# A selective-scan block between two quantised feed-forward layers: x quantiser, f_n and the norms' arithmetic moved in the order of four engines

## The diff under test

AHEAD_STATES loses (1, 1), whose dA goes to PSUM; dA for (3, 0) and (4, 0) is written at the end of the iteration ahead, and dA for (4, 1) behind the gates. f_n is written two tiles at a time between the evacuations of gate and up, in place of the head of ScalarE's order. The maxima, the scales and the two rounding instructions of the x quantiser stand later in the iteration on VectorE, with GpSimd's two products, ScalarE's magnitude and the transposes. Of the layer norms GpSimd keeps the power -0.5; adding eps and the shift -mean * rstd are VectorE instructions between scans, and the statistics of f come before scan (5, 1). The h quantiser's last product stands ahead of the previous iteration's last hC. The lines left out drop the two constant tiles and two semaphores.

```diff
@@ -40,7 +40,7 @@
     NC = NS // CN
     GC = 2
     NG = NC // GC
-    AHEAD_STATES = [(1, 1), (2, 0), (2, 1), (3, 0), (4, 0)]
+    AHEAD_STATES = [(2, 0), (2, 1), (3, 0), (4, 0)]
     BANK_STATES = [(c, j) for c in range(NC) for j in range(CN) if (c, j) not in AHEAD_STATES]
     RING = 4
     AHEAD = 5
...
@@ -328,21 +326,13 @@
             pool.wait_ge(S["ident_z"], 1)
             nc.gpsimd.affine_select(out=ident[:], in_=ident[:], compare_op=ALU.not_equal, fill=1.0, base=0,
                                     pattern=[[-1, P]], channel_multiplier=1).then_inc(S["ident_ok"], 1)
-            for t, v in ((minus_half, -0.5), (minus_one, -1.0), (eps, EPS)):
-                nc.gpsimd.memset(t[:], v).then_inc(S["half_ok"], 1)
+            nc.gpsimd.memset(minus_half[:], -0.5).then_inc(S["half_ok"], 1)
             nc.gpsimd.memset(nT[:, 0:TAPS - 1], 0.0).then_inc(S["zeros"], 1)
-            pool.wait_ge(S["half_ok"], 3)
-
-            def layer_norm(mv, rs, sh, a, b, name, n):
-
-                pool.wait_ge(S[name + "_stats"], n)
-                nc.gpsimd.tensor_tensor(rs[:, a:b], mv[:, a:b, 1], eps[:, a:b], ALU.add).then_inc(S[name + "_var"], 1)
+            pool.wait_ge(S["half_ok"], 1)
+
+            def one_over_std(rs, a, b, name, n):
                 pool.wait_ge(S[name + "_var"], n)
                 nc.gpsimd.tensor_tensor(rs[:, a:b], rs[:, a:b], minus_half[:, a:b], ALU.pow).then_inc(S[name + "_rstd"], 1)
-                nc.gpsimd.tensor_tensor(sh[:, a:b], mv[:, a:b, 0], minus_one[:, a:b], ALU.mult).then_inc(S[name + "_neg"], 1)
-                pool.wait_ge(S[name + "_rstd"], n)
-                pool.wait_ge(S[name + "_neg"], n)
-                nc.gpsimd.tensor_tensor(sh[:, a:b], sh[:, a:b], rs[:, a:b], ALU.mult).then_inc(S[name + "_shift"], 1)
 
             def by_block(dst, src, scale, nb, need, n, done):
 
@@ -361,17 +351,10 @@
             def iteration(k):
                 i = k.i
                 for c in range(NC):
-                    if c == 7 and k.norm:
-                        layer_norm(p_mv, p_rstd, p_shift, 0, TS, "p", norms(i))
-                    if c == 6 and k.head:
-                        a, b = k.head
-                        by_block(x_xn[:, a:b], x_q[:, a:b], x_sc[:, a:b], (b - a) * XB, "x_round", feeds(i - 1), "x_quant")
-                    if k.has_chunk(c - 1):
-                        hC_chunk(k, c - 1)
                     if c == 0 and k.end:
                         a, b = k.end
                         by_block(h_xn[:, a:b], h_q[:, a:b], h_sc[:, a:b], (b - a) * HB, "h_round", feeds(i - 3), "h_quant")
-                    if c == 1 and k.head:
+                    if c == 6 and k.head:
                         a, b = k.head
                         wait_past(pool, "x_trans", feeds(i - 2))
                         by_block(x_xn[:, a:b], f_n[:, a:b], x_inv[:, a:b], (b - a) * XB, "x_inv", feeds(i - 1), "x_norm")
@@ -379,8 +362,15 @@
                         a, b = k.body
                         wait_past(pool, "h_trans", feeds(i - 3) * NF)
                         by_block(h_xn[:, a:b], h[:, a:b], h_inv[:, a:b], (b - a) * HB, "h_inv", feeds(i - 2), "h_norm")
+                    if c == 7 and k.head:
+                        a, b = k.head
+                        by_block(x_xn[:, a:b], x_q[:, a:b], x_sc[:, a:b], (b - a) * XB, "x_round", feeds(i - 1), "x_quant")
                     if c == 7 and k.start:
-                        layer_norm(f_mv, f_rstd, f_shift, *k.start, "f", feeds(i))
+                        one_over_std(f_rstd, *k.start, "f", feeds(i))
+                    if k.has_chunk(c - 1):
+                        hC_chunk(k, c - 1)
+                    if c == 7 and k.norm:
+                        one_over_std(p_rstd, 0, TS, "p", norms(i))
 
             def quantize():
 
@@ -454,12 +444,20 @@
                     wait_past(act, "scan_ok", states(k.i, c - NC, j))
                     dA_state(k, c, j, dA_sb[AHEAD_STATES.index((c % NC, j))]).then_inc(S["dA_early"], 1)
 
+            def normalize_tile(dst, src, scale, shift, t):
+                return nc.scalar.activation(dst[:, t, :], src[:, t, :], ACT.Identity, scale=scale[:, t:t + 1],
+                                            bias=shift[:, t:t + 1])
+
             def normalize(dst, src, scale, shift, a, b, name, n):
                 act.wait_ge(S[name + "_shift"], n)
                 for t in range(a, b):
-                    last = nc.scalar.activation(dst[:, t, :], src[:, t, :], ACT.Identity, scale=scale[:, t:t + 1],
-                                                bias=shift[:, t:t + 1])
+                    last = normalize_tile(dst, src, scale, shift, t)
                 last.then_inc(S[name + "_norm"], 1)
+
+            def f_tiles(k, a, b):
+
+                for t in range(a, b):
+                    normalize_tile(f_n, fx[(k.n - 1) % RING], f_rstd, f_shift, t).then_inc(S["f_norm"], 1)
 
             def gate_up(k, t):
                 act.wait_ge(S["gu_ps"], tiles_before(k.i - 2) + (t - k.body[0] + 1))
@@ -480,12 +478,12 @@
                     a, b = k.body
                 if k.head:
                     ha, hb = k.head
-                    normalize(f_n, fx[(n - 1) % RING], f_rstd, f_shift, ha, hb, "f", feeds(i - 1))
+                    act.wait_ge(S["f_shift"], feeds(i - 1))
+                else:
+                    ha = hb = 0
                 dA(k, 1, 0)
-                dA_ahead(k, 3, 0)
-                dA_ahead(k, 4, 0)
+                dA(k, 1, 1)
                 dA(k, 3, 1)
-                dA(k, 4, 1)
 
 
                 if k.prep:
@@ -498,10 +496,17 @@
                                                     bias=conv_bt[:, hh:hh + 1])
                     last.then_inc(S["xc_ok"], 1)
                 if k.body:
-                    for t in range(a, b):
+                    gate_up(k, a)
+                f_tiles(k, ha, min(ha + 2, hb))
+                if k.body:
+                    gate_up(k, a + 1)
+                f_tiles(k, min(ha + 2, hb), hb)
+                if k.body:
+                    for t in range(a + 2, b):
                         gate_up(k, t)
                 if k.body or k.prep:
                     nc.scalar.preload_act_table_set(LN_EXP)
+                dA(k, 4, 1)
 
 
                 if k.prep:
@@ -512,8 +517,6 @@
                     act.wait_ge(S["y3_trans"], tails(i))
                     nc.scalar.copy(y3T[:].rearrange(flat), g_ps[:]).then_inc(S["y3_evac"], 1)
                 dA(k, 5, 0)
-                if k.head:
-                    magnitude(x_m[:, ha:hb], x_xn[:, ha:hb], "x", feeds(i - 1))
                 if k.prep:
                     act.wait_ge(S["dt_ps"], pr)
                     for hh in range(NH):
@@ -531,6 +534,8 @@
                     act.wait_ge(S["sp_relu"], pr)
                     nc.scalar.activation(a_ps[:], sp_exp[:], ACT.Identity, bias=1.0).then_inc(S["sp_one"], 1)
                     nc.scalar.activation(sp_ln[:], sp_exp[:], ACT.Ln, bias=1.0).then_inc(S["sp_ln"], 1)
+                if k.head:
+                    magnitude(x_m[:, ha:hb], x_xn[:, ha:hb], "x", feeds(i - 1))
                 if k.end:
                     for q in range(NF):
                         hidden_piece(k, q)
@@ -541,22 +546,23 @@
                 if k.prep:
                     act.wait_ge(S["dt_sum"], pr)
                     nc.scalar.copy(dt[1 - par][:], a_ps[:]).then_inc(S["dt_ok"], 1)
+                dA(k, 7, 0)
+                if k.body:
+                    magnitude(h_m[:, a:b], h_xn[:, a:b], "h", feeds(i - 2))
                 if k.head:
                     act.wait_ge(S["x_trans"], feeds(i - 1))
                     nc.scalar.copy(xqT[:, ha * P:hb * P], u_ps[:, ha * P:hb * P]).then_inc(S["x_evac"], 1)
-                dA(k, 7, 0)
-                if k.body:
-                    magnitude(h_m[:, a:b], h_xn[:, a:b], "h", feeds(i - 2))
                 dA(k, 7, 1)
                 if k.norm:
                     normalize(p_n, x1[(n + 2) % RING], p_rstd, p_shift, 0, TS, "p", norms(i))
                 dA(k, NC, 0)
-                dA_ahead(k, NC + 1, 1)
                 dA_ahead(k, NC + 2, 0)
                 if k.norm:
                     act.wait_ge(S["n_trans"], norms(i))
                     nc.scalar.copy(nT[:, TAPS - 1:], a_ps[:].rearrange(flat)[:, 0:L]).then_inc(S["n_evac"], 1)
                 dA_ahead(k, NC + 2, 1)
+                dA_ahead(k, NC + 3, 0)
+                dA_ahead(k, NC + 4, 0)
                 dA(k, NC, 1)
 
             run(iteration, {FIRST: plain, FIRST + 1: quantized})
@@ -625,11 +631,22 @@
                 for t in range(a, b):
                     last = nc.vector.bn_stats(bn[:, t, :], src[:, t, :])
                 last.then_inc(S[name + "_bn"], 1)
+
+            def merged(src, bn, mv, a, b, name, n):
                 dve.wait_ge(S[name + "_bn"], n)
                 nc.vector.memset(wait_pad[:], 0.0)
                 for t in range(a, b):
                     last = nc.vector.bn_aggr(mv[:, t, :], bn[:, t, :])
```

(84 more changed lines are left out.)

## The computation

```python
def _L0_attn_ref(x, ...):                        # 16 sequences of 256 tokens, 128 features
    xi, z = jnp.split(x @ in_proj_w.T, 2, axis=-1)                 # 256 + 256
    xc = _silu(causal depthwise conv of xi, 4 taps, + conv_b)
    xp = xc @ x_proj_w.T
    B, C = xp[..., 1:17], xp[..., 17:]                             # 16 states
    dt = softplus(xp[..., :1] @ dt_proj_w.T + dt_proj_b)
    dA = exp(dt * -exp(A_log)); dBx = (dt * xc) * B
    h_t = dA_t * h_(t-1) + dBx_t;  y_t = sum over states of h_t * C_t
    return ((y + xc * D) * _silu(z)) @ out_proj_w.T

def fp4_quant_dequant(x):                        # blocks of 16 along the last dim
    scale = max(amax(|xb|) / 6, 1e-12)
    return nearest of 0, .5, 1, 1.5, 2, 3, 4, 6 to |xb| / scale, with sign, * scale

def _L0_ffn_ref(x, ...):                         # 128 -> 352 -> 128
    h = _silu(fp4(x) @ fp4(w_gate).T) * (fp4(x) @ fp4(w_up).T)
    return fp4(h) @ fp4(w_down).T

x = x + 0.5 * _L0_ffn_ref(_layernorm(x), ...)
x = x + _L0_attn_ref(_layernorm(x), ...)
x = x + 0.5 * _L0_ffn_ref(_layernorm(x), ...)
```

## The kernel as it stood

| what | value |
|---|---|
| median of 3 runs | 809.58 us (808.76 to 810.99) |
| profiled execution | 809.93 us, span 807.9 us |
| busy: TensorE / VectorE / ScalarE / GpSimd | 577.5 / 718.8 / 525.3 / 563.5 us |
| hC products on GpSimd | 128, 359.8 us, mean 2811 ns |
| scans with dA in PSUM / in SBUF | 176, mean 1207 ns / 80, mean 1407 ns |

### Profiler output for the unedited kernel

How to read it: one execution, slowest core, us unless ns; L and a number is a source line. 1 busy time by engine, 2 the same in 40 slices (tenths; PEclk the granted TensorE clock), 3 DMA queues, 4 the chain that set the end, 5 groups by cost and what they waited for, 6 DMA issues and landing times. The chain is left out here.

```text
span 807.9 us, 9307 instructions
## 1 busy us (share of the span) xinstructions
PE 577.5 (71%) x2903; PEld 441.9 (55%) x2903; DVE 718.8 (89%) x1025; ACT 525.3 (65%) x1158; POOL 563.5 (70%) x380
## 2 busy tenths in 40 slices
PE   2657778787776768587787677785887858666555
PEld 1344556565554647465565556574756647555443
DVE  6342989999999999999999999999999998999742
ACT  3454867677776676867767766768677666764442
POOL 3341769686868777777868687777787786877532
PEclk9868888889898979899898979798989889887675
DMA  3004241524141413332332414233333224430000
GB/s 82 0 7 142 77 163 55 162 75 143 60 157 52 161 63 107 116 107 105 92 94 76 148 53 150 74 107 110 107 104 114 65 80 131 151 101 18 7 13 13
DMA packets 30093, 73.54 MB, mean 91 GB/s; under 512 B 3324, under 2 KB 13661, under 8 KB 30045
## 3 DMA queue, kind: packets, MB, share of 16 engines
q1 hardware_dynamic: 29056, 72.53, 28.0%
q10 hardware_dynamic: 988, 0.43, 0.2%
HBM read 70.33 MB, written 2.62 MB: 90 GB/s over the span
## 5 line engine op out<-in xcount | busy, mean ns | idle before, releaser
L358 POOL TENSOR_TENSOR hC<-hs,BC 128x1024 f32<-128x1024 f32 x128 | 359.8, 2811 | 30.5 <-DVE hs L670 29.2
L670 DVE TENSOR_TENSOR_SCAN hs<-dA_ps,dBx 128x512 f32<-128x512 f32 x176 | 211.2, 1207 | 5.8 <-ACT dA_ps L440 5.6
L440 ACT ACTIVATE dA_ps<-dt,negA 128x255 f32<-128x255 f32 x352 | 151.9, 467 | 56.7 <-DVE hs L670 56.4
L833 PE MATMUL y_ps<-ident,hC 128*128 128x128 f32 x1024 | 144.6, 288 | 17.0 <-POOL hC L358 16.7
L650 DVE TENSOR_TENSOR dBx<-BC,dtx_ps 128x1024 f32<-128x1024 f32 x128 | 152.7, 1193 | 0.0
L833 PEld LDWEIGHTS y_ps<-ident,hC 128*128 128x128 f32 x1024 | 125.8, 150 | 31.7 <-POOL hC L358 22.4
L670 DVE TENSOR_TENSOR_SCAN hs<-dA_sb,dBx 128x512 f32<-128x512 f32 x80 | 110.0, 1407 | 0.0
L847 PE MATMUL f_ps<-wguT,xqT 128*128 128x352 f32 x64 | 35.7, 649 | 63.0 <-ACT xc L497 63.0
L350 POOL TENSOR_TENSOR x_xn<-x_q,x_sc 128x256 f32<-128x256 f32 (+1 forms) x22 | 18.1, 821 | 84.3 <-DVE x_q L591 82.5
L854 PE MATMUL f_ps<-ident,h_xn 128*128 128x128 f32 (+1 forms) x128 | 24.4, 301 | 65.6 <-ACT hqT L475 51.4
L875 PE MATMUL a_ps<-nT,inT 128*128 128x256 f32 x256 | 70.5, 437 | 0.0
(11 more groups left out here) (144 smaller groups left out, 1193.8 us busy)
## 6 DMA issues: line engine op xcount, KB each, us to landing
BC<-bc_rows SPq DMA_DIRECT2D x64, 1024.0 KB, 6.1
fx<-in_L_attn_x_dram SPq DMA_DIRECT2D x16, 128.0 KB, 2.1
out_dram<-yo SPq DMA_DIRECT2D x16, 128.0 KB, 1.9
bc_rows<-bc SPq DMA_DIRECT2D x16, 32.0 KB, 1.5
in_raw<-in_L_attn_in_proj_w_dram ACTq DMA_DIRECT2D x1, 256.0 KB
sg<-in_L_ffn_w_down_dram SPq DMA_DIRECT2D x1, 176.0 KB, 3.2
sg<-in_L_ffn_w_gate_dram SPq DMA_DIRECT2D x2, 64.0 KB, 3.4
op_raw<-n_L_attn_out_proj_w_dram ACTq DMA_DIRECT2D x1, 128.0 KB
```

What stands on the lines that cost most here:

```text
L358: nc.gpsimd.tensor_tensor(hC[b][:], hs[b][:], C.unsqueeze(2).to_broadcast([P, CN, NH, L]), ALU.mult).then_inc(S["hC_ok"], 1)
L440: last = nc.scalar.activation(dst[:, hh, 1:L], dt[p][:, hh, 1:L], ACT.Exp, scale=negA[:, hh, s:s + 1])
L670: nc.vector.tensor_tensor_scan(hs[s][:, j].rearrange(flat), dA.rearrange(flat), dBx[c % 2][:, j].rearrange(flat), 0.0, ALU.mult, ALU.add). ...
L833: last = nc.tensor.matmul(y_ps[:, t, hh * P:(hh + 1) * P], hC[c % RING][:, j, hh, t * P:(t + 1) * P], ident[:], is_transpose=True, start=F ...
```

## Forecast, written ahead of the run

VectorE was taken as the bound: 2.7 us a sequence removed against 2.4 us added, about 0.3 us gained, 5 us in all, plus 2 to 3 us at both ends, gave 802 us, 785 to 819 in 8 of 10 cases.

## Measured

Change in run time: +4.9%.

The changed kernel takes 849.66 us (median of 5 runs, 846.37 to 851.46) where the kernel before took 810.99 us on the same chip: 1.0491 of it, 95% interval 1.0466 to 1.0516. It is 4.9% slower, 39 us. The profiled execution has a span of 844.6 us, against 807.9 us.

What follows compares the result with a forecast made beforehand.

Steps and rivals of the forecast that it cites:

- the worst case: Both eps additions wait nearly a 2.36 us product, scan (0, 1) or (4, 1) 0.5 us for dA: 821 us.
- VectorE's idle time in the steady part: Only VectorE's gains and losses per sequence were counted: about 0.3 us gained a sequence, 5 us in all.
- the moved x quantiser: Behind the maxima of h and scan (5, 0), where GpSimd idled 3.56 us; some 1.5 us of waiting goes.
- another as possible: Later p_n and filling (4, 0) just ahead of dA(0, 1) may cost a dA wait; no size in the sum.
- The waits for GpSimd: On VectorE, eps additions for f and p held by hC products: 1 us apiece, 2.4 us with additions' and shifts' work.
- What was said to be removed: Per sequence on VectorE, x scaling, (1, 1) scan, h quantiser's add and a dA wait: together 2.7 us less.
- the x scaling: First scaling of x_am on VectorE, 1.64 us, loses some 1.5 us of waiting for GpSimd's hC product.
- The add of the h quantiser: On VectorE, 2.10 us against 1.59 for its twin; should find hC finished, 0.5 us less.
- The scan of (1, 1): On VectorE, reads PSUM: 1.21 us against 3.09 for two from SBUF, 0.3 us less.
- The wait for dA: VectorE's 0.39 us wait before scan (7, 0) goes, since the copy of xqT moves behind it.
- The two ends: At the kernel's start and end, where VectorE waits in a chain: 2 to 3 us gained in all.
- the earlier statistics of f: At the ends, f's statistics come earlier and f_n stands between the gates; part of the 2 to 3 us gained.

## Looking back

### Why the prediction was wrong

The forecast was 802 us, 785 to 819, and faster at 0.58; 849.66 us were measured, 4.9% over before. The range missed by 31 us, and even the worst case that was named, 821 us, was too good. "Steady part" stands for the 14 sequences between the first and the 15th product y * zs.

**The step that failed: VectorE's idle time in the steady part was put at nothing, and this is the main cause of the slowdown.** The prediction counted only what became of VectorE's own instructions, took the moved x quantiser as work that finds GpSimd idle, let one wait for dA go and named another as possible, outside the sum; what stands behind the x quantiser's instruction on ScalarE was not asked. ScalarE works in program order, and the change put the magnitude of x, which waits for GpSimd's product with the scales, ahead of the copies of hqT, whose input was ready. The magnitude waited 1.79 us, the copies began 1.70 us behind dBx of chunk 6 in place of 0.17 us ahead of it, TensorE sat idle for 5.13 us in place of 2.71, and the down product reached VectorE late: 12.7 us of waiting for f_ps in the steady part against 0.7. VectorE's idle time there rose from 9.0 to 28.9 us, and that is 19.9 of the 21.3 us lost in it. With the copies alone put back ahead of the magnitude it fell to 8.0 us, and the kernel took 830.45 us, 19.2 less. In two further pairs of kernels that differ only in this order it was worth 29.4 us (844.48 to 815.07) and 27.1 us (861.40 to 834.32).

**The waits for GpSimd were seen, and their sum came out, in part by luck.** The prediction said that the additions of eps, on VectorE, can be held by a running hC product, took 1 us apiece, and 2.4 us a sequence for both additions and both shifts. In the steady part the four took 33.6 us, 2.4 a sequence. But the addition for p took 1.79 us in most sequences with four tiles, ending with the product: 386.24 + 1.79 = 388.03 against 385.64 + 2.37 = 388.01. The one for f took 0.14 us in 8 of 10 of them, since the late work before it had moved the product. With the hqT copies first the two took 2.26 and 1.14 us: the first loss had hidden part of this one.

Once the copies stand first, these waits are the larger of the two losses. With eps on GpSimd as well the kernel took 815.07 us, and the wait had passed to the shift of f, 2.30 us in place of 0.15. With the shift of f also moved behind dBx of chunk 8 it took 796.65 us, 0.9835 of before: 33.8 us less than with the copies first alone, 18 of them by the last move. With eps on GpSimd and the magnitude left ahead of the copies only 5.2 us were won (844.48 us); what the last move brings in that order was not run.

The Trainium skill, "SBUF — State Buffer", section "Who interferes with whom", says that VectorE and GpSimd share a pair of ports that one of them holds for a whole instruction, and that what counts for VectorE is a one-source instruction in a two-port mode, or two inputs in SBUF while GpSimd reads SBUF. The traces agree for two elements (2.26 us) as for four (2.30 us). They agree on the other side too: with all of p's arithmetic on GpSimd, its power on two elements took 2.08 us during VectorE's quantiser, 0.70 us otherwise.

**The worst case was added up wrongly.** It had both additions of eps wait nearly a whole product of 2.36 us, and 0.5 us more for dA, and called this 0.8 us a sequence and 821 us. By the prediction's own terms that is 2.7 us taken away against some 4.7 + 0.4 + 0.5 us added, about 2.9 us a sequence and some 850 us in all. That this is near the measured time is chance: in the changed kernel the additions did not wait that long together.

**What was said to be removed was removed.** In the steady part the x scaling fell from 1.33 us on average to 0.12. The add of the h quantiser takes 1.62 us where it took 2.10. The scan of (1, 1) reads PSUM at 1.21 us. VectorE's busy time in the steady part changed as these terms add up, by 0.1 us a sequence (589.35 to 590.73 us). With both losses mended (796.65 us) it was 561.5 us.

**The wait for dA** of 0.39 us before scan (7, 0) went as forecast, but one of 0.37 us for dt and one of 0.28 us before scan (6, 0) took its place, both downstream of the late copies: the copy of dt waited for TensorE, which came late from the down product, and dA for (6, 0) stands behind the copies.

**The two ends failed too.** They were forecast 2 to 3 us shorter and got 15.4 us longer: 5.9 us in the fill, 9.6 us from the product y * zs of sequence 15 on. Without scans the chain passes from h to the scales, x_xn, x_m, the hqT copies, the down product, and only then VectorE's rounding of x, which the change had put behind the residual. From one h to the next it took 16.0 and 17.1 us near the end of the span, against 14.2 and 12.9. The prediction credited the earlier statistics of f and did not add up this chain. With the copies first the fill lost 2.0 us in place of 5.9, but the two stretches near the end still took 17.0 and 14.5 us. The cause of what is left at the ends stays open: no run put the rounding back alone.

### What to carry to other kernels

When work is moved later on one engine, look at every engine that handles it: what stands behind its instruction in program order waits with it, though it has nothing to do with it. A very small instruction of VectorE can cost as much as the large GpSimd product beside which it is put (2.30 us beside a product of 2.35). Its price is set by its place, and it shows as a long duration, not as idle time. After one wait is taken out, read where the next such instruction stands before counting the gain: two edits in one loop were worth 24 us when each was made alone (19.2 and 5.2) and 34.6 us together.

### What the runs showed of the hardware

That TensorE's wait for the copies also made its own work slower was not expected. Stretches of the changed kernel ahead of the down product and in it, in two sequences:

```profile
core 0: us, PE busy (x) PEld busy (x) DVE busy (x) ACT busy (x) POOL busy (x), PEclk, DMA share, GB/s
...
378.00:382.00 4.00, 4.00 (x34) 4.00 (x33) 2.92 (x5) 0.99 (x3) 3.79 (x2) 0.88 0.00 0
...
421.00:424.00 3.00, 2.82 (x14) 2.79 (x15) 2.62 (x12) 2.31 (x7) 1.65 (x1) 0.50 0.11 46
424.00:428.00 4.00, 4.00 (x26) 4.00 (x26) 2.10 (x3) 0.45 (x2) 3.25 (x2) 0.66 0.00 0
```

TensorE had idled for 5.13 us in both sequences. In the one that starts at 403.60 us the granted clock was 0.50 after it, the lower level of 1.2 GHz, and still mostly so in the down product, whose 24 matmuls took 4.26 us. In the sequence before, the clock was back earlier (0.88 between 378 and 382 us) and they took 3.15 us. In the kernel before the change TensorE idled for 2.71 us at this place, the clock stayed at 1.00, and they took 2.91 us. VectorE's wait for yo was 1.97 us in the one and 0.86 us in the other, and the sequences took 46.57 and 45.50 us in turn. The Trainium skill, "TensorE: Matmul & The Clock Gate", section "What's actually happening", says that an idle TensorE is throttled to 1.2 GHz and work releases it again. The traces agree: 0.50 after the 5.13 us of idling, 1.00 again from 427 us on, within the down product.
